# TensorE's program of the attention written out for all eight rows, the other engines' loops kept

**Profile.** The page is one execution under the profiler, slowest core; times in us unless marked ns, Lnnn a source line. Parts: engine busy times, 40 slices in busy tenths (PEclk is TensorE's granted clock), DMA queues, the critical chain, the costliest instruction groups (busy, mean ns, idle before and its releaser), DMA issues. The chain is left out here.

```text
span 859.9 us, 24498 instructions
## 1 busy us (share of the span) xinstructions
PE 709.3 (82%) x7520; PEld 418.6 (49%) x7520; DVE 673.1 (78%) x1770; ACT 525.2 (61%) x1030; POOL 367.1 (43%) x951
## 2 busy tenths in 40 slices
PE   1977189999998998998999899899999783699980
PEld 0443045555554554554555455455554273266760
DVE  6665477898896896897789689689888169859888
ACT  0554206777775775776677577577777742578742
POOL 4454213565563564556356356455655641100000
PEclk9998656999997998999799799899999987599995
DMA  4799970222221222112121121211210000000003
GB/s 129 261 383 380 357 215 21 60 56 68 62 55 47 59 56 69 46 52 63 46 60 55 47 60 56 69 46 53 62 29 4 2 1 2 0 1 1 1 2 98
DMA packets 67515, 67.31 MB, mean 78 GB/s; under 512 B 10002, under 2 KB 58068, under 8 KB 67412
## 3 DMA queue, kind: packets, MB, share of 16 engines
q1 hardware_dynamic: 67412, 65.84, 24.7%
HBM read 33.17 MB, written 31.72 MB: 75 GB/s over the span
## 5 line engine op out<-in xcount | busy, mean ns | idle before, releaser
L926 DVE TENSOR_REDUCE nmax<-psum 128x1 f32<-128x512 f32 (+3 forms) x768 | 409.4, 594 | 81.4 <-PE psum L770 80.2
L897 ACT ACTIVATE probs<-psum 128x512 f32<-128x512 f32 x640 | 348.0, 597 | 158.3 <-PE psum L798 156.6
L766 PE MATMUL psum<-k_st,q_st 48*128 48x512 bf16 (+3 forms) x1024 | 268.1, 320 | 22.9 <-DVE psum L976 21.2
L703 POOL TENSOR_SCALAR_AFFINE_SELECT probs<-probs 128x256 f32<-128x256 f32 (+1 forms) x448 | 188.7, 441 | 218.5 <-ACT probs L897 218.4
L798 PE MATMUL psum<-q_st,k_st 51*128 51x512 bf16 (+3 forms) x1024 | 220.5, 311 | 19.8 <-issue 16.7
L768 PE MATMUL psum<-diag_r,diag_l 64*128 64x128 bf16 x1024 | 210.4, 227 | 0.0
L770 PE MATMUL psum<-diag_r,diag_l 64*128 64x64 bf16 x1024 | 187.6, 195 | 0.0
L815 PE MATMUL psum<-probs,v_aug 128*17 128x512 f32 (+3 forms) x2048 | 171.1, 454 | 1.3 <-POOL probs L703 1.3
L770 PEld LDWEIGHTS psum<-diag_r,diag_l 64*128 64x128 bf16 x1024 | 103.0, 101 | 43.1 <-issue 7.6
L798 PEld LDWEIGHTS psum<-q_st,k_st 51*128 51x128 bf16 x1024 | 70.0, 96 | 88.5 <-ACT probs L897 39.0
L766 PEld LDWEIGHTS psum<-k_st,q_st 48*128 48x128 bf16 x1024 | 89.3, 95 | 38.1 <-DVE psum L976 21.6
(11 more groups left out here) (174 smaller groups left out, 802.5 us busy)
## 6 DMA issues: line engine op xcount, KB each, us to landing
q_st<-q_scratch SPq DMA_DIRECT2D x128, 96.0 KB, 2.4
k_st<-k_scratch SPq DMA_DIRECT2D x128, 96.0 KB, 2.4
q_scratch<-probs SPq DMA_DIRECT2D x16, 384.0 KB, 3.4
k_scratch<-probs SPq DMA_DIRECT2D x16, 384.0 KB, 3.1
v_scratch<-v_out SPq DMA_DIRECT2D x8, 544.0 KB, 3.6
v_aug<-v_scratch SPq DMA_DIRECT2D x64, 68.0 KB, 1.9
q_scratch<-probs SPq DMA_DIRECT2D x16, 256.0 KB, 3.3
k_scratch<-probs SPq DMA_DIRECT2D x16, 256.0 KB, 3.0
```

What stands on the lines that cost most here:

```text
L703: ins = nc.gpsimd.affine_select(out=v, in_=v, compare_op=ALU.is_ge, fill=0.0, base=0, pattern=[[0, v.shape[1]], [1, P]], channel_multiplie ...
L766: nc.tensor.matmul(bank[:, a * w:(a + 1) * w], q_st[r0:r0 + KR, s, qb * P:w], k_st[r0:r0 + KR, s, 0:w], start=True, stop=False)
L897: nc.scalar.activation(probs[:, p % 2, g, j % 2], psum[:, exp_bank(p, j), :], ACT.Exp, scale=SCALE).then_inc(s_prob, 1)
L926: nc.vector.tensor_reduce(nmax[:, p % 2, qb, combos[0]:combos[-1] + 1:2], bank[:, 0:len(combos) * w].rearrange("p (a n) -> p a n", n=w), A ...
```

**Starting point.**

- median of 3 runs: 866.17 us (861.71 to 866.98)
- the profiled execution: 861.67 us, span 859.9 us
- granted TensorE clock, mean: 0.898
- PE busy: 709.3 us (82%), 7520 matmuls
- DVE busy: 673.1 us (78%)
- ACT busy: 525.2 us (61%)
- POOL busy: 367.1 us (43%)
- instruction fetches, queues q8 and q14: 77 and 26 packets, 1.26 and 0.21 MB

**Computes.**

```python
Q, K, V = (split_heads(layernorm(X) @ W.T) for W in (W_q, W_k, W_v))   # (8, 16, 512, 16)
A1 = where(causal, Q[..., :8] @ K[..., :8].T / sqrt(8), -inf)
A2 = where(causal, Q[..., 8:] @ K[..., 8:].T / sqrt(8), -inf)
O = (softmax(A1) - lam * softmax(A2)) @ V                              # per row and head
O = O / rms(O) * rms_scale * 0.2
x = X + layernorm(O @ W_o.T)
x = x + layernorm(ffn_light(x) + scatter(ffn_heavy(top-128 tokens of each row) * score))
```

**Change tried.** TensorE's attention body, until now called for row 0, for a loop over rows 1 to 6 and for row 7, is called eight times with the row as a number. Its waits become constants and its instructions of rows 1 to 6 stand six times in its program. Order and arithmetic are the same, and the programs of SyncE, GpSimd, ScalarE and VectorE keep `over_rows`.

```diff
                     if n >= 1:
                         max_transpose((0, n - 1, n - 1))
-                over_rows(pe, body)
+                for b in range(B):
+                    body(b)
                 last = (B - 1, PAIRS - 1, PAIRS * B - 1)
```

**After the run.** The edit saved 3.6% of the run time.

| | before | after |
|---|---|---|
| median | 864.08 us (861.71 to 866.98, 4 runs) | 832.35 us (829.63 to 833.86, 4 runs) |
| ratio, 95% interval | | 0.9639 (0.9607 to 0.9671) |
| profiled execution, its span | 861.67, 859.9 us | 831.27, 829.5 us |
| granted clock, mean | 0.898 | 0.925 |
| packets on instruction queues q8 and q14 | 77 and 26 | 60 and 26 |

The medians are 31.7 us apart. First the page of after, in 40 slices of 20.7 us.

The account below looks back on a forecast made before the run. TensorE was taken to bound the attention; its five jumps back cost 7.5 us each, 1.5 us per row stays for other engines' jumps, so 5 x 6.0 = 30 us off 866 gives about 837 us, range 826 to 858.

Parts of the forecast that it names:

- TensorE bounds the attention: In the attention, TensorE is busy 58.6 of 61 us in an undisturbed stretch, while ScalarE waits for it.
- The jump is paid twice: At TensorE's jump back: 3.3 to 3.4 us of standstill, then granted clock 0.54 for 10 us.
- The sum of one jump: TensorE's jump costs 7.5 us: 71.5 us from jump to jump less 64 for eight undisturbed pairs; five are 37 us.
- I leave it 1.5 us of standstill per row: At row ends, the other engines' remaining jumps, ScalarE's at most 2.84 us, still hold TensorE 1.5 us per row.
- too short for a long fall of the clock: On TensorE at row ends, the 1.5 us of standstill left per row would not lower the clock for long.
- The likeliest miss: Remaining standstill near 2 us still drops TensorE's clock at each jump; only 1.4 us per row come back, 859 us.
- The way to the other side: TensorE's longer written-out program stalls while fetched, say twelve stops of 7.5 us against five: 919 us; held unlikely.

**Why the prediction was right, and where two of its terms missed.**

The gain comes from TensorE's five jumps back. The change took 31.7 us from the median, and the trace shows 33.4 us gone from the attention (eight rows, each of eight pairs of heads). Before, each jump back held TensorE still for 3.1 to 3.5 us, and its granted clock was then at 0.50, the level of 1.2 GHz, for some 9 us after work resumed; after the change the idle time without a cause (16.7 us before line 798) is 0 and the clock is 1.00 from 200 to 640 us. With two jumps put back (three turns of two rows) the kernel took 840.3 us, with two standstills of 3.5 and 3.8 us, and its rows between jumps were as fast as straight code, so it is the jumps and not the computed waits.

Point by point:

- "TensorE bounds the attention": right. VectorE and ScalarE waited 31 and 32 us less for it after the change, and their own work didn't change.
- "The jump is paid twice", standstill and slow clock: right. A standstill of 3.5 us put into the straight program, without a jump, dropped the clock at all five places and took the kernel from 832.35 to 855.4 us, 5.1 us per place in the trace. The jumps cost 6.8 each, 1.3 to 1.7 us more, and the clock stayed low longer behind them. Why is open: of the two jumps with two rows in a turn one cost 5.5 us and one 6.7, and by the medians that run paid 4.0 per jump, so the excess doesn't come with every jump.
- The sum of one jump, 7.5 us (3.4 of standstill and 4.1 of slow clock, from 71.5 us per row less eight pairs of 8.0): mis-sized. It measured 6.8, about 3.3 and 3.4, and 33.9 us for the five against the 37 predicted. The step that failed took the undisturbed pair from one place, 8.00 us; that was the shortest pair of the row. The usual pair is 8.06, one is 8.15 and the first of a row 8.22 to 8.40, so that a straight row is 64.9 us and not 64.
- "I leave it 1.5 us of standstill per row" for the other engines' jumps, 7.5 us in all: failed. They cost nothing that can be measured. ScalarE's first exponential of the next row starts 0.47 us after the start of the copy before it, the distance that the two have within a row, and with all five engines written out the kernel took 833.1 us, no less than the 832.35 of the change. ScalarE's gap of 2.84 us in the trace of before was a wait for TensorE, as the trace said; the prediction read it as a bound on ScalarE's own jump and then put the jump near the bound. What sets the price is the length of the turn. With turns of two rows on the other four engines, q14 fetched 78 packets instead of 26, VectorE stood for 3.1 us at its jump, TensorE waited 1.57 us for ScalarE and the kernel took 836.95 us. So TensorE does wait some 1.5 us where the others' jumps have to fetch, and each such place costs 2.3 us by the medians and 3.4 to 4.4 in the trace; the prediction gave the wait to jumps that have nothing to fetch.
- A standstill of 1.5 us is "too short for a long fall of the clock": half right. Standstills of 1.7 us put in without a jump cost 1.3 us where the clock stayed and 2.2 us where it fell, at three of five places, for 3 to 4 us; the kernel took 839.8 us. The likeliest miss, that the other engines' jumps still drop the clock in every row and the time is 859 us, did not come: after the change TensorE had no wait over 0.6 us from 134 to 650 us except one of 0.8.
- The way to the other side, stops while the longer program is fetched (919 us): did not happen. TensorE's list of waits has no entry "issue" between 134 and 650 us, and fewer packets came on q8, TensorE's instruction queue, 60 instead of 77; each jump of the kernel before had fetched three to four more.

The two terms missed in opposite directions, 37 for 34 and 7.5 for nothing, and that the forecast gain of 30 us came out so near the measured 31.7 is in part luck. (866 less 30 is 836; the forecast said 837.) Of the 33.4 us gained in the attention the profiled execution gave 2.5 back in the stages behind it, which the prediction had taken as fixed; whether the median did so too is not known.

On the fetching, "Runtime: NRT & Kernel Launch" of the Trainium skill, section "Instruction fetch mechanics", says that prefetch is sequential, and that a taken branch to a place outside the held pages forces a fetch of the target before execution goes on. The traces agree: 3.1 to 3.8 us of standstill and three to four more packets per jump on TensorE, and on the other engines no gap at the jump until their turn was doubled, when 78 packets came instead of 26.

**What to carry to other kernels.**

Look, on the engine that bounds the stage, for idle time once per turn that no wait explains, and count what follows it too: here 3.4 us of standstill was 6.8 us of time. In this kernel a loop cost by its jumps back and not by its computed waits, and only where the turn was long enough to be fetched again; write out, or give more rows to a turn of, the engine that bounds the stage, and leave the short loops of the others alone: giving those two rows per turn cost 4.6 us here. To price a repeated stop, take the distance between like marks over many turns with and without it, and not one good stretch.

**What the runs showed of the hardware.**

- A chain of 64, 22 and 10 semaphore increments on TensorE, behind a wait for its own last tile, held the engine for 10.0, 3.5 to 3.6 and 1.7 us: 0.15 us for each further one, where 64 of them had been expected to take 3 us.
- A standstill of 10.0 us cost 1.8 us of slow clock in the profiled pairs (27.63 to 28.83 us for 16.46), one of 3.5 us 1.5: between these two the price of the slow clock hardly depends on how long the engine had stood. Behind 1.7 us it came at three places of five, and a place cost 2.2 us where it came and 1.3 where it didn't. Behind the five jumps of the kernel before it cost 3.4, behind the two of the loop with two rows in a turn 2.1 and 2.9.
- Written out six times over, TensorE's attention was fetched with fewer packets than as a loop (60 against 77), and no stop without a wait shows in the 516 us from 134 to 650 us. The other four engines' loop of one row in a turn was fetched with fewer packets than their straight code (26 against 43), and with two rows in a turn with more (78).
